# Bias of the late norms on ScalarE, y's norm one step later from two sum buffers, and new orders on VectorE, ScalarE and GpSimd

**Profile.** How to read it: one execution, slowest core, us unless ns; L and a number is a source line. 1 busy time by engine, 2 the same in 40 slices (tenths; PEclk the granted TensorE clock), 3 DMA queues, 4 the chain that set the end, 5 groups by cost and what they waited for, 6 DMA issues and landing times.

```text
span 678.9 us, 14607 instructions
## 1 busy us (share of the span) xinstructions
PE 556.1 (82%) x5408; PEld 443.7 (65%) x5408; DVE 542.6 (80%) x1415; ACT 258.0 (38%) x603; POOL 292.2 (43%) x374
## 2 busy tenths in 40 slices
PE   3547699888988888888988888888988888888764
PEld 2546487666766677666766677666766677676652
DVE  4869987889878878888878878888878878888772
ACT  3224354433344344433343344433343344433321
POOL 3134545443435455443434455443444455444511
PEclk9668799999999999999999999999999999999896
DMA  9000000000000000000000000000000000000000
GB/s 269 15 0 1 1 2 16 1 17 16 18 16 16 17 17 15 3 17 16 18 16 16 17 17 9 9 17 16 18 16 16 17 16 9 3 9 9 9 16 20
DMA packets 14045, 13.14 MB, mean 19 GB/s; under 512 B 2576, under 2 KB 13712, under 8 KB 13968
## 3 DMA queue, kind: packets, MB, share of 16 engines
q1 hardware_dynamic: 12608, 10.82, 5.3%
q10 hardware_dynamic: 1360, 1.31, 0.6%
HBM read 7.93 MB, written 4.19 MB: 18 GB/s over the span
## 4 chain that ended last, share of the span: by engine, by line
DVE 37%; PE 21%; issue 17%; POOL 14%; ACT 9%; ACTq 1%; DVEq 0%; POOLq 0%
PE psum L893 10%; POOL scores L486 9%; DVE nmr L1553 8%; DVE mix L1492 6%; PE psum L907 5%; DVE late L1595 4%; PE psum L900 4%; DVE late L1228 4%; ACT late L712 3%; ACT scores L705 3%; POOL rstd L479 2%; DVE kd L1502 2%; DVE attn L1518 2%; ACT sig_g L691 2%; DVE stats L1536 2%
## 5 line engine op out<-in xcount | busy, mean ns | idle before, releaser
L893 PE MATMUL psum<-mix,proj_t 128*128 128x128 f32 x768 | 112.2, 292 | 25.4 <-DVE mix L1492 24.3
L893 PEld LDWEIGHTS psum<-mix,proj_t 128*128 128x128 f32 x768 | 100.1, 199 | 42.7 <-DVE mix L1492 40.8
L469 POOL TENSOR_TENSOR rstd<-veps,neg_half 128x1 f32<-128x1 f32 x32 | 35.1, 1096 | 187.7 <-DVE veps L1548 187.7
L1553 DVE SCALAR_TENSOR_TENSOR nmr<-mv,rstd 128x1 f32<-128x1 f32 x64 | 56.7, 886 | 65.6 <-POOL rstd L479 65.3
L671 ACT COPY rv<-psum 128x512 f32<-128x512 f32 x32 | 18.8, 586 | 226.6 <-PE psum L893 226.6
L1013 PE MATMUL psum<-down_t,hq_t 128*128 128x256 f32 x384 | 94.1, 396 | 8.9 <-ACT hq_t L720 8.9
L486 POOL TENSOR_SCALAR_AFFINE_SELECT scores<-scores 128x512 f32<-128x512 f32 x128 | 83.3, 684 | 34.7 <-ACT scores L705 34.6
L1013 PEld LDWEIGHTS psum<-down_t,hq_t 128*128 128x128 f32 x384 | 72.0, 194 | 27.9 <-ACT hq_t L720 19.0
L1492 DVE SCALAR_TENSOR_TENSOR mix<-shift,mu,x_t 128x128 f32<-128x128 f32 x256 | 80.4, 357 | 4.5 <-POOL shift L457 4.5
L885 PE MATMUL psum<-gu_hi,xq_hi 128*128 128x512 f32 (+1 forms) x192 | 68.5, 438 | 1.5 <-DVE u L1632 1.1
L705 ACT COPY scores<-psum 128x512 f32<-128x512 f32 x128 | 64.9, 589 | 1.8 <-PE psum L1077 1.8
(11 more groups left out here) (134 smaller groups left out, 1104.5 us busy)
## 6 DMA issues: line engine op xcount, KB each, us to landing
x_tok<-in_L_attn_x_dram SPq DMA_DIRECT2D x32, 128.0 KB, 2.2
out_dram<-late_down SPq DMA_DIRECT2D x32, 128.0 KB, 1.7
late_down<-in_L_ffn_w_down_dram SPq DMA_DIRECT2D x1, 704.0 KB, 8.5
late<-in_L_ffn_w_gate_dram SPq DMA_DIRECT2D x1, 640.0 KB, 6.7
late<-in_L_ffn_w_up_dram SPq DMA_DIRECT2D x1, 640.0 KB, 7.2
scores<-in_L_attn_W_r_dram ACTq DMA_DIRECT2D x1, 256.0 KB, 3.5
scores<-in_L_attn_W_v_dram ACTq DMA_DIRECT2D x1, 256.0 KB, 6.2
scores<-in_L_attn_W_g_dram ACTq DMA_DIRECT2D x1, 256.0 KB, 7.7
```

What stands on the lines that cost most here:

```text
L893: mm = t_.matmul(dst[:, m * P:(m + 1) * P], proj_t[:, i, k, m * P:(m + 1) * P], mix[:, slot, i, k], start=(k == 0), stop=(k == KC - 1))
L1553: v.scalar_tensor_tensor(nmr[:, i:i + 1], mv[:, i, 0:1], -1.0, rstd[:, i:i + 1], ALU.mult, ALU.mult).then_inc(sem, 1)
```

**Timings so far.**

| what | value |
|---|---|
| time, median of 2 runs | 682.57 us (681.37 to 683.76) |
| the profiled execution | 681.0 us, span 678.9 us |
| PE busy | 556.1 us (82%) |
| DVE busy | 542.6 us (80%) |
| ACT busy | 258.0 us (38%) |
| POOL busy | 292.2 us (43%) |
| chain that ended last, by engine | DVE 37%, PE 21%, issue 17%, POOL 14%, ACT 9% |
| `nmr` on DVE (x64) | 56.7 us busy, 65.6 us idle before it |

**Task.**

```python
def attn(x):                                  # B, T, C = 4, 1024, 256; 16 heads of 16
    xx = concat([x[:, 1:2], x[:, :-1]], axis=1) - x
    r, k, v = ((x + xx * mix_i) @ W_i.T for i in "rkv")
    g = sigmoid((x + xx * mix_g) @ W_g.T)
    # per head: state = state * w + k v^T ; out = state r
    y = scan(r, k, v, exp(-exp(time_decay))) * g @ W_o.T
    return layernorm(y) * ln_gamma + ln_beta

def ffn(x):                                   # hidden 704; blocks of 16
    q = fp4_quant_dequant                     # per block: max|x|/6, round to the FP4 grid
    h = silu(q(x) @ q(w_gate).T) * (q(x) @ q(w_up).T)
    return q(h) @ q(w_down).T

x = layernorm(x + attn(x))
return layernorm(x + ffn(x))
```

**Modification.** The instruction `minus_mean` on VectorE is gone. ScalarE makes the same bias itself in two small operations (`bias`): minus the mean, then times rstd. The sum before y's norm goes to a buffer of its own with two slots, and ScalarE applies y's norm one step later than before, between `tanh_g` and `copy_v`. GpSimd makes the third root ahead of the masks, and of the first four weight pieces it dequantizes the fourth after the masks and the next difference. VectorE has a new order of its step: the mixes of r and v come first, then the hidden product; g and k mixes, the y sum and the norm statistics move, and each norm's statistics, moments and veps now follow each other directly. On ScalarE `copy_hidden` comes ahead of `copy_x`.

```diff
--- before.py
+++ after.py
@@ -35,7 +35,7 @@
-N1, N2, N3 = 5, 4, 5
+N1, N2, N3 = 5, 3, 4
@@ -168,6 +168,7 @@
+        y_sum = sb("y_sum", [P, 2, C])
@@ -273,6 +274,7 @@
+        x_shift, y_shift = sem("x_shift"), sem("y_shift")
@@ -492,7 +494,7 @@
                 for n in range(NT + DEEP):
                     p = n - 1
                     if n == 0:
-                        for i in range(4):
+                        for i in range(3):
                             dequantize(i)
                     if live(p):
                         if p == 0:
@@ -508,13 +510,15 @@
                         pad_hidden()
                     if live(n - 3):
                         scale_hidden(n - 3)
+                    if live(n - DEEP):
+                        third_rstd(n - DEEP)
                     if live(n):
                         for i in range(QUADS):
                             mask(n, i)
-                    if live(n - DEEP):
-                        third_rstd(n - DEEP)
                     if live(n + 1):
                         difference(n + 1)
+                    if n == 0:
+                        dequantize(3)
                     if live(p):
                         scale_x(p)
 
@@ -727,20 +731,31 @@
                 s.copy(xq_lo[:, m % 2], B_T[:, 0:C].rearrange("p (k n) -> p k n", k=KC)
                        ).then_inc(xq_t_ready, 1)
 
+            def bias(i, moments, value, rsem, rvalue, shift):
+
+                act.wait_ge(moments, value)
+                s.activation(nmr[:, i:i + 1], mv[:, i, 0:1], ACT.Copy, scale=-1.0).then_inc(shift, 1)
+                act.wait_ge(rsem, rvalue)
+                act.wait_ge(shift, 2 * rvalue - 1)
+                s.activation(nmr[:, i:i + 1], nmr[:, i:i + 1], ACT.Copy, scale=rstd[:, i:i + 1]
+                             ).then_inc(shift, 1)
+
             def normalise_x(p):
 
-                act.wait_ge(norm2_step, N2 * (p + 1))
+                bias(1, norm2_step, N2 * p + 2, x_rstd, p + 1, x_shift)
+                act.wait_ge(x_shift, 2 * (p + 1))
                 wait(act, norm3_step, N3 * (p - TPB) + 1)
                 normalised(x1[:, p % TPB], u, 1, x1_done)
 
             def normalise_y(m):
 
-                act.wait_ge(norm3_step, N3 * (m + 1))
+                bias(2, norm3_step, N3 * m + 3, y_rstd, m + 1, y_shift)
+                act.wait_ge(y_shift, 2 * (m + 1))
                 act.wait_ge(y_stored[m % 2], 16 * (m // 2) + 1)
-                normalised(y_out[:, m % 2], u2, 2, y_ready)
+                normalised(y_out[:, m % 2], y_sum[:, m % 2], 2, y_ready)
 
             def tiles():
-                for n in range(NT + DEEP):
+                for n in range(NT + DEEP + 1):
                     if live(n - 3):
                         silu(n - 3)
                     if live(n):
@@ -753,6 +768,8 @@
                         low_x(n - 2)
                     if live(n):
                         tanh_g(n)
+                    if live(n - DEEP - 1):
+                        normalise_y(n - DEEP - 1)
                     if n == 0:
                         for i in range(4):
                             high_part(i)
@@ -769,12 +786,10 @@
                     if n == 1:
                         for i in range(4, 8):
                             high_part(i)
+                    if live(n - 3):
+                        copy_hidden(n - 3)
                     if live(n + 1):
                         copy_x(n + 1)
-                    if live(n - 3):
-                        copy_hidden(n - 3)
-                    if live(n - DEEP):
-                        normalise_y(n - DEEP)
 
             def run(general):
                 if general:
@@ -1547,12 +1562,6 @@
                 dve.wait_ge(sem, value)
                 v.tensor_scalar(veps[:, i:i + 1], mv[:, i, 1:2], EPS, None, ALU.add).then_inc(sem, 1)
 
-            def minus_mean(i, rsem, rvalue, sem):
-
-                dve.wait_ge(rsem, rvalue)
-                v.scalar_tensor_tensor(nmr[:, i:i + 1], mv[:, i, 0:1], -1.0, rstd[:, i:i + 1],
-                                       ALU.mult, ALU.mult).then_inc(sem, 1)
-
             def hstep(m, k):
 
                 if not live(m):
@@ -1587,50 +1596,50 @@
                     drain = not live(n)
                     if n == 0:
                         weights(0, 1)
+                        dve.wait_ge(mu_in, 16 * 4)
                     if n == 2:
                         for i in range(4, 8):
                             low_part(i)
+                    if live(n):
+                        mix_in(n, R)
+                        mix_in(n, V)
                     if live(m3):
                         dve.wait_ge(sig_ready, m3 + 1)
                         v.tensor_tensor(hid, sig_all, up_out, ALU.mult).then_inc(hid_step, 1)
                     hstep(m3, 0)
                     if live(n):
-                        mix_in(n, R)
+                        mix_in(n, G)
                     hstep(m3, 1)
-                    if live(n):
-                        mix_in(n, V)
                     hstep(m3, 2)
+                    if live(m4):
+                        dve.wait_ge(down_done, m4 + 1)
+                        wait(dve, y_ready, m4 - 1)
+                        v.tensor_tensor(y_sum[:, m4 % 2], B_S0[:, 0:C], x1[:, m4 % TPB], ALU.add
+                                        ).then_inc(norm3_step, 1)
                     hstep(m3, 3)
                     if live(p):
                         gated_out(p)
                         if p % TPB != TPB - 1:
                             state_half(p)
-                    if live(m4):
-                        dve.wait_ge(down_done, m4 + 1)
-                        wait(dve, y_ready, m4)
-                        v.tensor_tensor(u2, B_S0[:, 0:C], x1[:, m4 % TPB], ALU.add
-                                        ).then_inc(norm3_step, 1)
+                    if live(n):
+                        mix_in(n, K)
                     hstep(m3, 4)
-                    if live(n):
-                        mix_in(n, G)
                     between(n, 0)
                     between(n, 1)
                     if live(p):
                         dve.wait_ge(wo_done, p + 1)
                         statistics(B_GATE[:, 0:C], 0, norm1_step)
-                    if live(n):
-                        mix_in(n, K)
-                    if live(p):
-                        moments(0, norm1_step, N1 * p + 1, drain)
+                        moments(0, norm1_step, N1 * p + 1, True)
                         steady(0, norm1_step, N1 * p + 2)
                     if n == 0:
                         weights(2)
-                    hstep(m3, 5)
                     if live(p):
                         if p == 0:
                             dve.wait_ge(ln_in, 16 * 2)
                         v.scalar_tensor_tensor(u1, B_GATE[:, 0:C], mv[:, 0, 0:1], gamma_b,
                                                ALU.subtract, ALU.mult).then_inc(norm1_step, 1)
+                    hstep(m3, 5)
+                    if live(p):
                         between(n, 2)
                         dve.wait_ge(norm1_step, N1 * p + 4)
                         dve.wait_ge(rstd_ready, p + 1)
@@ -1641,40 +1650,31 @@
                         between(n, 3)
                         dve.wait_ge(norm1_step, N1 * p + 5)
                         statistics(u, 1, norm2_step)
+                        moments(1, norm2_step, N2 * p + 1, True)
+                        steady(1, norm2_step, N2 * p + 2)
                     if live(n):
                         keys(n)
-                    if live(p):
-                        moments(1, norm2_step, N2 * p + 1, drain)
-                        steady(1, norm2_step, N2 * p + 2)
                     hstep(m3, 6)
                     between(n, 4)
                     if live(m4):
                         dve.wait_ge(norm3_step, N3 * m4 + 1)
-                        statistics(u2, 2, norm3_step)
+                        statistics(y_sum[:, m4 % 2], 2, norm3_step)
+                        wait(dve, y_ready, m4)
+                        moments(2, norm3_step, N3 * m4 + 2, True)
+                        steady(2, norm3_step, N3 * m4 + 3)
+                    if live(p) and p % TPB != TPB - 1:
+                        state_next(p)
                     if live(n):
                         gate_power(n)
-                    if live(p):
-                        minus_mean(1, x_rstd, p + 1, norm2_step)
-                    if live(m4):
-                        moments(2, norm3_step, N3 * m4 + 2, drain)
-                    if live(p) and p % TPB != TPB - 1:
-                        state_next(p)
-                    if live(m4):
-                        steady(2, norm3_step, N3 * m4 + 3)
                     between(n, 5)
                     between(n, 6)
-                    for k in range(4):
-                        xstep(p, k)
-                    if live(m4):
-                        minus_mean(2, y_rstd, m4 + 1, norm3_step)
```

(3 more changed lines are left out.)

**After the run.** Change in run time: -3.7%.

The changed kernel takes 657.32 us (657.23 to 657.41); the ratio to the kernel before is 0.963, with a 95% interval of 0.956 to 0.970. It is faster by 25 us. The prediction of 630 us, with a range from 606 to 654 us, was too low: it forecast about twice the gain.

A forecast was written before the change was run, and what follows sets the result against it. VectorE sets the pace at 19.13 us a tile; afterwards the late difference plus 5.6 us to the gated output bounds it near 17.5 us. Sum: 682.6 - 49 - 4 = 630 us, 8 in 10 between 606 and 654.

The forecast's parts named there:

- 1.6 us from each of some 30 tiles: Steady state: a tile's period falls from 19.13 us to near 17.5 us, about 49 us over some 30 tiles.
- 4 us at the start: First step: the fourth dequantize behind the masks removes VectorE's 4.54 us wait for the second difference; 4 us counted.
- The waits go: VectorE's x and y norms: about 2.6 us of other work covers x's 2.2 us; y's wait leaves the path.
- the time inside the two products of mean and rstd: VectorE's x and y instructions: about 1.2 us of x's 1.34 us and about 0.4 us inside y's read as waiting.
- VectorE alone would need about 15.8 us a tile: VectorE's work per tile after both instructions leave it: about 15.8 us, with TensorE at about 16 us.
- The difference of neighbouring tokens ends late, and that gives 17.5 us a tile: GpSimd's difference ends only near 343.6 (before: 344.9); VectorE's first mixes wait for it, then 5.6 us to the gated output.
- the 11.8 us of the sum: The part of the 17.5 us period up to the difference's end, forecast near 343.6 on the trace.
- the 5.6 us counted: VectorE's stretch from the first mixes, waiting for the difference, to the gated output: 5.6 us.

**Why the prediction was too low.**

The prediction had a gain of 53 us in two parts: 1.6 us from each of some 30 tiles, since VectorE would no longer wait for two roots, and 4 us at the start. The measured gain was 25 us. The main cause is VectorE's new order, which puts instructions that read two SBUF tensors at the moment when GpSimd is busy: with only VectorE's order put back and all the rest of the change kept, the kernel took 611.85 us, 45 us less than the whole change. With nothing but two pairs of mixes moved out of GpSimd's way it took 621.3 us, 36 us less. (A mix is VectorE's product of token difference and mixing factor, added to x.)

1. The waits go: right for those in which VectorE stood idle, 0.39 us for the normalised x and 2.22 us for y's root; neither is left. Making the third root ahead of the masks, alone, brought the kernel before from 682.6 to 649.1 us. But the prediction also took the time inside the two products of mean and rstd for waiting for roots, and that was wrong. In the trace before, x's root had ended at 338.54 us, the product with it began at 338.72 and ended at 340.06 us, together with GpSimd's product hq (340.05 us); with no GpSimd instruction beside it, it took 0.15 us. So it was with the product for y and GpSimd's difference: together 1.6 us a tile in which GpSimd held up VectorE. Removing the products did not remove that: the next instruction in the place took it over (state, 0.79 us for 0.19).

2. "VectorE alone would need about 15.8 us a tile": this step failed. Measured are 16.9 us of instructions and 1.0 us between them, of which a single wait has 0.27 us, in a tile of 17.88 us. Durations of the trace before do not hold here, since GpSimd's four masks, 2.58 us, ran there mostly inside VectorE's wait of 2.22 us. With the wait gone the two engines run side by side, and the same instructions are longer: x_mag 0.61 us for 0.28, the two late x_grid steps 0.73 and 0.84 for 0.42, state 0.79 for 0.19, a mix 0.45 for 0.34. That is 2.5 us a tile, on the engine that sets the pace. Two runs show the cause. With the mixes of r and v moved behind the first hidden step, so that GpSimd's last two operations fall beside a product that reads PSUM, these four mixes took 1.13 us in place of 1.96 us, the tile 16.85 to 17.05 us and the kernel 621.3 us. With five extra sums on GpSimd in its idle time, which nobody waits for, the mixes beside them doubled and the kernel took 720.6 us.

3. "The difference of neighbouring tokens ends late, and that gives 17.5 us a tile": this sum came near, and only in part for its own reason. The difference ended 11.5 us after the gated output (VectorE's product of attention and gate), near the 11.8 us of the sum. VectorE, stretched as it was, came to the mixes 0.2 us later still, so it did not wait for it there, which the forecast had it do. From the mixes to the end of the gated output it took 6.2 us in place of the 5.6 us counted: this is the term of the sum that was too small, by the longer mixes. The tile was thus 0.37 us too short in the sum, 10 us over 27 tiles. That the sum came so near is partly luck: the late difference and the stretched VectorE happened to reach the mixes at almost the same time.

4. Put at nothing: TensorE's clock. The new order gathers TensorE's idle time in one place, 1.7 to 2.5 us ahead of the output product, where it had 0.44 us. In five tiles the granted clock fell from 1.0 to about half of 2.4 GHz after that gap, and each of these took 19.4 to 19.6 us; the last interval was 1.6 us longer as well. Three idle products put into the gap kept the clock up and brought the kernel to 648.3 us, so this cost 9 us. Why it fell in these tiles and not in the others with the same gap stays open. The Trainium skill, TensorE: Matmul & The Clock Gate, section What's actually happening, has the same two levels, the low one after idle time; the trace agrees, with 0.58 of 2.4 GHz over a window that reaches into the low stretch of such a tile, and 1.00 in the tile behind it.

5. The start: 4 us of gain forecast, 4.4 us of loss measured. VectorE's first mixes began 2.7 us sooner, but six of them, 3.35 us, now stood ahead of the first gated output in place of four, 1.59 us, so that it came only 0.95 us sooner. With the fourth dequantize behind them the masks waited for ScalarE's copies of the scores instead; they began 5 us sooner but took 4.7 us in place of 2.4, the last two of them after the last copy had ended and beside VectorE's quantization of weights, at 1.35 us each in place of 0.64: there GpSimd was stretched too. Putting the dequantize back cost 1.2 us, within the spread of its runs (656.80 to 662.57 us). The next three tiles then took 5.4 us longer. In one of them the mixes in front keep the hidden product behind a difference that is late because of the dequantizing: 24.2 us in all kernels with the mixes in front, 22.1 to 22.6 us in the others. The rest of the 5.4 us is not settled; a kernel whose first tiles are those of before, with only the later third roots moved, took 2.1 us longer than the profile of before in the same three tiles. In the first of the three the granted clock averaged 0.85 in the kernel before, 0.70 in that one and 0.68 in the changed kernel, which may be this rest.

Together: 10 us of regular tiles, 9 us of clock and 8.4 us at the start come to the 27 us by which the forecast was off. The sum is rough: the forecast's 30 tiles had a gain for the three at the start as well, and that is made up by small gains elsewhere, such as 1.6 us behind the last gated output.

**What to carry to other kernels.**

Durations from a trace in which two engines took turns are no durations for a schedule in which they run side by side: before summing, ask which of the instructions will now fall beside the other engine's, and whether both work on SBUF. A small instruction with a long time need not wait for its input: look at which instruction of another engine ends when it ends. An instruction that reads PSUM is the one to put beside a busy GpSimd. And idle time of TensorE that is gathered into one gap can cost more than the same time spread out, as the 9 us won back by idle products show: before, TensorE stood idle for 2.4 us of a tile in several gaps, and its clock stayed at 1.00 from the fourth interval to the last; after the change 1.7 us a tile were idle, in most tiles all in one gap.

**What the runs showed of the hardware.**

GpSimd's operations that read SBUF hold up VectorE instructions with two SBUF inputs: five extra sums of 0.73 us a piece in each tile doubled a mix from 0.30 to 0.61 us, and left a product out of PSUM at 0.87 us and a reduction with one input at 0.89 us. A product of one number per partition took 1.34 us in place of 0.15 and ended within 0.01 us of GpSimd's product of 1.53 us beside it. Memsets on GpSimd did not touch the mixes (446 ns on average with and without twelve extra memsets a tile), but held up a one-input instruction of VectorE from SBUF to SBUF of 0.18 us, which took up to 3.06 us between 130 and 580 us; the kernel with them took 711.9 us for 657.3. The Trainium skill, SBUF — State Buffer, section SBUF: two separate sides, says that VectorE and GpSimd share a port pair which one of them holds for a whole instruction, VectorE's side being instructions in a two-port mode, or with two SBUF inputs against a GpSimd operation that reads. The half on two inputs agrees with these runs, and so does the hold for a whole instruction, by that end within 0.01 us. Whether the held-up one-input instruction ran in a two-port mode, no trace shows. Why it took 0.26 us in most tiles, beside the same memsets, and 2.8 us or more in others stays open.
